# Gated context attention through the product of kv with its own transpose, and the feed-forward two steps sooner

## The diff under test

The scores are computed as x (kv kv^T) and no longer as (x kv) kv^T. The product kvkv (256 x 256 for each batch) is made before the batch's x is there. The row-major kv, its bias add on DVE, the broadcast load of the bias and the intermediate oT are gone. The softmax on the scores stands two offsets sooner, and so does the whole feed-forward, the wide layer's beginning and its end of steps (TAIL = SH - 2).

```diff
 SH = T_LAG + 2
+TAIL = SH - 2
...
-        WIDE_AT = 67 + SH
-        WIDE_FROM = 83 + SH
-        WIDE_READY = 89 + SH
+        WIDE_AT = 67 + TAIL
+        WIDE_FROM = 83 + TAIL
+        WIDE_READY = 89 + TAIL
...
-        LAST_AT = {0: 50 + SH, 4: 20 + SH}
+        LAST_AT = {0: 50 + TAIL, 4: 20 + SH}
...
             def gated_softmax(b, o):            # TensorE
-                if o == 18:
+                if o == 16:
                     bank, n = take("kvT", b)
                     pe.matmul(bank[0:L, 0:S], wk[:, :], cx[:, bs], start=True, stop=True).then_inc(gfull[n], 1)
-                    bank, n = take("kv", b)
-                    for q in range(2):
-                        a = pe.matmul(bank[:, q * L:(q + 1) * L], cx[:, b * S + q * P:b * S + (q + 1) * P], wk[:, :],
-                                      start=True, stop=True)
+                if o == 18:
+                    result(pe, "kvT", b)
+                    bank, n = take("kvkv", b)
+                    for c in range(C):
+                        a = pe.matmul(bank[:, c * S:(c + 1) * S], kvT[:, c * P:(c + 1) * P], kvT[:, :], start=True, stop=True)
                     a.then_inc(gfull[n], 1)
                 if o == 20:
                     pe.wait_ge(x_done[0], b + 1)
                     transpose_batch(X[:, 2 * b:2 * b + 2, :], "x1T", b)
                 if o == 22:
                     result(pe, "x1T", b)
-                    result(pe, "kv", b)
-                    bank, n = take("ctx", b)
-                    for c in range(C):
-                        a = pe.matmul(bank[0:L, 0:S], kv[:, c, :], XT[:, c, bs], start=c == 0, stop=c == 1)
-                    a.then_inc(gfull[n], 1)
-                if o == 24:
-                    result(pe, "ctx", b)
-                    result(pe, "kvT", b)
+                    result(pe, "kvkv", b)
                     bank, n = take("sim", b)
                     for q in range(2):
-                        a = pe.matmul(bank[:, q * D:(q + 1) * D], oT[:, q * P:(q + 1) * P], kvT[:, :], start=True, stop=True)
+                        for c in range(C):
+                            a = pe.matmul(bank[:, q * D:(q + 1) * D], XT[:, c, b * S + q * P:b * S + (q + 1) * P], kvkv[:, c, :],
+                                          start=c == 0, stop=c == 1)
                     a.then_inc(gfull[n], 1)
...
-                        feed_forward(b, o - SH)
+                        feed_forward(b, o - TAIL)
...
             def gated_softmax(b, o):            # ScalarE
-                if o == 19:
+                if o == 17:
...
-                        full(act, "sim", b - 1)
+                        full(act, "kvkv", b - 1)
                     bank, n = full(act, "kvT", b)
                     act.activation(kvT[:, :], bank[0:L, 0:S], ACT.Identity, bias=bk[:, 0:1]).then_inc(gread[n], 1)
+                if o == 19:
+                    if b > 0:
+                        full(act, "sim", b - 1)
+                    bank, n = full(act, "kvkv", b)
+                    act.activation(kvkv[:, :, :], bank[:, :].rearrange("p (c s) -> p c s", c=C), ACT.Copy,
+                                   scale=D ** -0.5).then_inc(gread[n], 1)
                 if o == 23:
-                    bank, n = full(act, "ctx", b)
-                    act.activation(oT[:, :], bank[0:L, 0:S], ACT.Copy, scale=D ** -0.5).then_inc(gread[n], 1)
-                if o == 25:
...
                     act.activation(z[:, :, :], bank[:, :].rearrange("p (t d) -> p t d", t=2), ACT.Copy).then_inc(gread[n], 1)
-                if o == 28:
+                if o == 26:
...
             def gated_softmax(b, o):            # VectorE
-                if o == 19:
-                    if b > 0:
-                        full(dve, "ctx", b - 1)
-                    bank, n = full(dve, "kv", b)
-                    dve.tensor_tensor(kv[:, :, :], bank[:, 0:2 * L].rearrange("p (t d) -> p t d", d=L),
-                                      bkb[:, :].unsqueeze(1).broadcast_to([P, 2, L]), ALU.add).then_inc(gread[n], 1)
...
-                if o == 26:
+                if o == 24:
                     result(dve, "sim", b)
...
-                if o == 27:
+                if o == 25:
...
-                if o == 29:
+                if o == 27:
...
-                if o == 30:
+                if o == 28:
                     ln_apply(1, b)
...
-                        feed_forward(b, o)
+                        feed_forward(b, o + SH - TAIL)
```

More of the change, by code:

```diff
@@ L140, in build @@
         bk = sb("bk", [L, 1])
-        bkb = sb("bkb", [P, L])
         gam = sb("gam", [P, D])
@@ L144, in build @@
         kvT = sb("kvT", [L, S])
-        kv = sb("kv", [P, 2, L])
-        oT = sb("oT", [L, S])
+        kvkv = sb("kvkv", [P, 2, S])
         z = sb("z", [P, 2, D])
@@ L623, in fill_tail @@
                         pe.wait_ge(n_out.sem, n_out.done(2 * B - 1))
-                    times = 0 if any(f_unit(o - SH, 41) is not None for b, o in tasks(sub, s)) else 2
+                    times = 0 if any(f_unit(o - TAIL, 41) is not None for b, o in tasks(sub, s)) else 2
                 elif sub == 4 and 0 <= s < T_LAG:
@@ L1139, in _ @@
             load(bk[:, :], t["bk"].rearrange("(l o) -> l o", o=1), "a0")
-            load(bkb[:, :], t["bk"].partition_broadcast(P), "x1")
             load(gam[:, :], t["gamma"].partition_broadcast(P), "x1")
@@ L1280, in background @@
                                            ALU.add).then_inc(x_biased, 1)
-                    if sub == 0 and o == 52 + SH and stop > 3:
+                    if sub == 0 and o == 52 + TAIL and stop > 3:
                         low_activations(0, b, xt_wide)
@@ L1288, in background @@
                     if sub == 0 and stop > 1:
-                        if o == 26:
+                        if o == 24:
                             pool.wait_ge(x1_step, 8 * b + 3)
                             pool.tensor_tensor(xrs[:, :], xve[:, :], mhalf[:, 0:2], ALU.pow).then_inc(x1_rstd, 1)
-                        if o == 29:
+                        if o == 27:
                             ln_root(1, b)
                     if sub == 0 and stop > 2:
-                        if o == 31:
+                        if o == 29:
                             pool.wait_ge(f_step, 10 * b + 3)
                             pool.tensor_tensor(frs[:, :], fve[:, :], mhalf[:, 0:2], ALU.pow).then_inc(f_rstd, 1)
-                        if o == 48:
+                        if o == 46:
                             ln_root(2, b)
@@ L1751, in add_out @@
                     dve.wait_ge(ld["a0"], 64)
-                    dve.wait_ge(ld["x1"], 48)
+                    dve.wait_ge(ld["x1"], 32)
                 bank, n = full(dve, "out", sub, b)
```

## What the kernel has to compute

```python
def _L0_xattn_ref(p, k_v, W_k, b_k, ln_gamma, ln_beta):
    kv = k_v @ W_k.T + b_k
    out = jnp.einsum('bij,bjd->bid', p, kv)
    scale = IMAGE_DIMS ** (-0.5)
    sim = jnp.einsum('bid,bjd->bij', out, kv) * scale
    mu = jnp.mean(sim, axis=-1, keepdims=True)
    var = jnp.var(sim, axis=-1, keepdims=True)
    sim = (sim - mu) * jax.lax.rsqrt(var + EPS) * ln_gamma + ln_beta
    attn = jax.nn.softmax(sim, axis=-1)
    return attn
...
x = _layernorm(x + _L0_attn_ref(x, ...))
x = _layernorm(x + _L0_xattn_ref(x, ctx_512, ...))
x = _layernorm(x + _L0_ffn_ref(x, ...))
x = _layernorm(x + _L1_attn_ref(x, ...))
...
```

## Baseline

| what | before |
|---|---|
| median of 3 runs | 780.44 us (778.26 to 788.36) |
| the profiled execution: its time, its span | 774.09 us, 772.1 us |
| PE busy | 693.7 us, 90% |
| PE weight loads | 537.5 us, 70% |
| DVE busy | 435.6 us, 56% |
| ACT busy | 279.9 us, 36% |
| POOL busy | 190.6 us, 25% |
| PE in 140 to 170 us | 24.12 us busy of 30, granted clock 0.89 |
| PE in 200 to 230 us | 27.13 us busy of 30, granted clock 1.00 |

### One profiled run, no edit

One profiled execution on the slowest core, in us unless ns is written; L12 is line 12 of the kernel. 1 busy time (PEld: TensorE's weight loads), 2 busy tenths in 40 slices (PEclk: granted clock), 3 DMA queues, 4 the chain that ended last, 5 costly groups with the idle time before them and its releaser, 6 DMA issues. The chain is left out here.

```text
span 772.1 us, 13123 instructions
## 1 busy us (share of the span) xinstructions
PE 693.7 (90%) x4630; PEld 537.5 (70%) x4630; DVE 435.6 (56%) x955; ACT 279.9 (36%) x639; POOL 190.6 (25%) x226
## 2 busy tenths in 40 slices
PE   8789988698899999998999998799897999999992
PEld 6346654465476888887898797544554688888882
DVE  1243567748663644564554556444652377777777
ACT  4013644945515351460361243103344422222220
POOL 4011101303211431450351232230011124433421
PEclk9888999989999999999999999997998999999997
DMA  6995720002120101010020020642430001111101
GB/s 199 199 326 146 185 42 2 1 2 81 42 76 1 28 12 35 28 40 7 1 78 0 0 43 1 155 133 44 82 84 2 1 22 41 61 41 41 57 4 54
DMA packets 36894, 46.27 MB, mean 60 GB/s; under 512 B 4336, under 2 KB 28784, under 8 KB 36848
## 3 DMA queue, kind: packets, MB, share of 16 engines
q1 hardware_dynamic: 36336, 45.52, 21.8%
q10 hardware_dynamic: 512, 0.13, 0.1%
HBM read 31.81 MB, written 13.63 MB: 59 GB/s over the span
## 5 line engine op out<-in xcount | busy, mean ns | idle before, releaser
L1673 DVE TENSOR_REDUCE nmx<-pS 128x4 f32<-128x1024 f32 (+1 forms) x48 | 58.7, 1223 | 99.4 <-PE pS L538 99.4
L1386 ACT ACTIVATE pbuf<-pTO 128x1024 f32<-128x1024 f32 x48 | 49.1, 1023 | 109.3 <-PE pTO L558 109.3
L1223 POOL TENSOR_TENSOR pbuf<-pbuf,rinv 128x512 f32<-128x512 f32 x48 | 49.9, 1040 | 149.3 <-DVE rinv L1716 149.3
L1376 ACT ACTIVATE pbuf<-pS,nmax 128x128 f32<-128x128 f32 (+1 forms) x128 | 52.3, 417 | 91.7 <-DVE nmax L1710 91.5
L1229 POOL TENSOR_TENSOR rstd<-veps,mhalf 128x2 f32<-128x2 f32 x24 | 16.7, 697 | 213.1 <-DVE veps L1738 213.1
L1506 ACT ACTIVATE sg<-pS 128x512 f32<-128x512 f32 x34 | 20.3, 597 | 103.9 <-PE pTO L795 52.6
L993 PEld LDWEIGHTS pG<-wr,hid 128*128 128x128 f32 x408 | 53.2, 191 | 5.0 <-issue 2.5
L993 PE MATMUL pG<-wr,hid 128*128 128x256 f32 x408 | 54.4, 283 | 2.2 <-DVE X L2082 2.2
L2082 DVE SCALAR_TENSOR_TENSOR X<-pG,cwe,X 128x256 f32<-128x256 f32 x136 | 56.2, 475 | 0.0
L795 PE MATMUL pS<-XTr,wr 128*128 128x512 f32 x204 | 54.2, 402 | 0.0
L945 PE MATMUL pG<-stk,qr 128*128 128x512 f32 x192 | 51.5, 407 | 2.2 <-DVE X L2004 2.2
(11 more groups left out here) (209 smaller groups left out, 1445.7 us busy)
## 6 DMA issues: line engine op xcount, KB each, us to landing
stk<-qk_stacks SPq DMA_DIRECT2D x64, 192.0 KB, 4.4
wqkv<-in_wexp SPq DMA_DIRECT2D x17, 384.0 KB, 3.0
qk_stacks<-kr SPq DMA_DIRECT2D x8, 512.0 KB, 3.1
qk_stacks<-qr SPq DMA_DIRECT2D x8, 512.0 KB, 5.0
ww<-in_wwide SPq DMA_DIRECT2D x8, 512.0 KB, 3.6
qk_stacks<-kr SPq DMA_DIRECT2D x8, 256.0 KB, 2.2
qk_stacks<-qr SPq DMA_DIRECT2D x8, 256.0 KB, 3.6
X<-in_x SPq DMA_DIRECT2D x4, 256.0 KB, 3.0
```

The costliest lines, as they stand in the source:

```text
L1223: pool.tensor_tensor(v, v, rinv[:, u % N_P, 0:n].unsqueeze(2).broadcast_to(list(v.shape)), ALU.mult).then_inc(normed.sem, 1)
L1376: e = act.activation(dst[:, h, :], src[:, h, :], ACT.Exp, bias=nmax[:, u % N_P, h:h + 1], accum_out=rsum[:, u % N_P, h:h + 1])
L1386: act.activation(pexp[:, n % N_E, :, :], pTT[:, :, :], ACT.Exp).then_inc(n_exp.sem, 1)
L1673: dve.reduce_max(dst, pSS[:, :, :].rearrange("p e (h k) -> p e h k", h=4 if kind == "first" else 2), AX.X, negate=True).then_inc(n_max.sem, 1)
```

## On the chip

Faster: a run takes 1.1% less time than it did.

With the change the kernel takes 769.95 us (median of 4 runs, 764.97 to 772.85); before it took 780.47 us (778.26 to 788.36, with one run more than at the prediction). The medians are 10.5 us apart. The ratio, which is not formed from these two medians, is 0.9891 with a 95% interval of 0.9844 to 0.9938: 8.5 us faster, with 4.8 to 12.2 us inside the interval.

What follows compares the result with a forecast made beforehand. PE was taken to set the pace where the change acts. Slack of two steps, -1.0 us, filled waits, -1.0, and added PE work, +0.2, made about -2 us: 778.5 us, range 769 to 786 us.

Steps and rivals of the forecast that it cites:

- the case given 0.92: Whole kernel: time within 2% of the kernel before; faster by over 2% was given 0.05, slower by over 2% 0.03.
- Its two gains: 1.0 us from the slack of two steps taken out behind step 64, and 1 us from waits filled before it.
- two steps give back only their slack: Step 64's filler to the wide layer's first score: work stays, so two steps save 2 x 0.5 = 1.0 us.
- Earlier batches may fill some of PE's waits: Before step 64: the shorter latency may let earlier batches fill some of PE's waits, put at 1 us.
- PE's own work grows by 0.2 us a batch: Row-major kv, ctx and old scores go, kvkv and new scores come: 0.2 us more, mostly where PE work isn't pressing.
- The strongest way to slower: Feed-forward waits for pr as long again in three more batches, 3 x 3.4 us, ending at about 789 us; no own chance.
- The other rival: All the tail is a chain of latencies, so two steps give back the full 4.2 us; no own chance.

## Review

### Why the prediction was right about the way, and too small

The time, 769.95 us, lay in the forecast range of 769 to 786 us, at its fast end, and within 2% of the kernel before was the case given 0.92; but the forecast of 778.5 us meant 2 us, and the kernel gained 8.5 us by the ratio (4.8 to 12.2). What the forecast had right is where the change acts. Its two gains were each too small, and about half of the measured gain is the granted clock, for which its sum had no term.

The main cause of the gain that is the change's own is the tail of the first feed-forward, from the last turned scores of the first attention (step 59) to the wide layer's first score: 85.8, 85.4, 87.0 and 85.2 us in four profiles of programs with the old tail, 81.4, 81.2, 81.4 and 80.2 us in four with the change. That is 4.8 us in the mean, and the steps just ahead of it (46 to 59) kept their 39 us.

The rest is the clock that the executions were granted. Each has its mean granted clock on record. In the executions that the ratios count, the mean is 0.960 for the kernel before (50 executions) and 0.973 with the change (8). At a clock of 0.968 the kernel before took 771.58 and 771.80 us and the change 767.29 us. A straight line through all 58, with one slope for the clock and one step for the change, puts the change at 4.7 us at the same clock (standard error 0.7), and 0.01 of the clock at 6.0 us (0.4). This is an estimate, but it agrees with the tail's 4.8 us, and so do two more pairs of kernels: with more filler in the second attention of both, 4.0 us (0.4), and with one filler matmul less in the kernel before and one more in the change, 4.8 us (1.2). So of the 8.5 us some 4 to 5 us are the change, and the rest goes with the clock.

- **PE sets the pace in the tail; two steps give back only their slack, 1.0 us.** The direction was right and the size too small. The slack is the filler (matmuls without a reader, which keep PE busy), 1.2 us less, and PE's waits, 1.4 us less (7.5 to 6.0 us in the tail): 2.6 us in all, where the forecast had averaged slack over all 34 steps and taken two average steps. It had counted 3.4 us of waits in these 34 steps, where there were 5.8 us; that alone would have made its 1.0 us into 1.1. Of the waits, those for pr, the product of the feed-forward's two halves, hardly fell (4.7 to 4.5 us in the longest two); gone are small ones, such as 0.4 us for the row-major kv, which the change takes out, and 0.4 us for the normalised x.
- **Earlier batches may fill some of PE's waits ahead of step 64, worth 1 us.** The mechanism was right, the term mis-sized: one of the first batch's down-projection units, 1.9 us of PE work, and four transposes of pr for it, about 0.6 us, moved from behind step 59 into steps 46 to 59, and these got no longer. With the feed-forward left where it was and only the scores and the softmax moved, there was nothing of it: from step 46 to the wide layer's first score 128.0 us against 125.3. With the feed-forward sooner and the wide layer where it was, 124.0 us; with both, 120.8. The filler, the waits and this work together are some 5 us; 3.4 us at 1.2 GHz in the tail of the first profile with the change took a part of it back there, and the one profile of the change with a tail wholly at 2.4 GHz has the shortest, 80.2 us.
- **PE's own work grows by 0.2 us a batch.** It held: kvkv cost 1.1 us and the new scores 1.9 us, as read from matmuls of the same shapes.
- **The strongest way to slower, feed-forward waiting for pr again in three more batches, +10 us.** It did not come: the two longest waits for pr behind step 59 were 2.8 and 1.9 us before and 2.8 and 1.7 us after.
- **The other rival, a tail that is all latency, -4.2 us.** Its number is close to the tail's 4.8 us, but not its reason: PE stayed 93% busy there (75.3 of 81.4 us), and what it gained is counted above.
- **What the sum had no term for: the granted clock.** The instructions of the second narrow attention, which comes behind the wide layer, are the same in both kernels. It took 78.2 us in both profiles of the kernel before, with the granted clock at 1.2 GHz for 10.2 us of it, and 73.5 and 76.6 us in the two profiles of the change. With one filler matmul of about 0.2 us taken out of the kernel before, and nothing else, it took 73.5 us too, and the kernel was 3.3 us faster (ratio 0.9958, 0.9926 to 0.9989), while at the same clock it differed by only 0.4 us (0.5). So a part of the measured 8.5 us is time that the kernel before loses at a place which it could leave without the change. That the measured time lies at the fast end of the range, and not in its middle, is luck as far as the forecast goes.

The first attention's steps 0 to 46 show the clock's part too. They took 93.9 to 100.0 us in profiles of programs without the change and 94.7 to 103.9 us with it, and their length went with their granted clock and not with the change: 94.7 us at 0.92 and 97.7 us at 0.90 without it, 94.7 us at 0.93 and 97.3 us at 0.90 with it. Why the clock fell at the same place of the second attention in both profiles of the kernel before, and whether the change or only a shift in time is what raised the clock, stays open: with 0.2 us less work the fall was gone from the one kernel, and with 0.2 us more it did not come in the other.

The Trainium skill, in the page "TensorE: Matmul & The Clock Gate", section "Part 1: The HAM clock gate", says that the moments at which the clock changes are not tied to the start of a kernel, so that one kernel shows different cold stretches from run to run. The first attention agrees: in two executions of the kernel before, steps 0 to 46 took 94.7 us at a granted clock of 0.92 and 100.0 us at 0.86. The second attention of the kernel before doesn't show it: there the fall came 25.7 and 25.8 us behind the first score.

### What to carry to other kernels

When a pipeline's step is taken out, don't price it by the mean slack of the steps: look which units cross the border into a stretch with waits, because those are paid in full. Cut both traces into stages at marks that both have, with the granted clock beside each; a stage with the same instructions and another length isn't the change's doing until an experiment that shifts it alone has said so. And time a change of 1% in a kernel with clock falls by many executions, and compare them at the same granted clock: one execution of the full change can be 761 or 779 us, and 8.5 us of measured gain were 4 to 5 us at the same clock.

### What the runs showed of the hardware

The granted clock fell where PE was seldom idle: in the 4 us ahead of the fall at 524.4 us, in the second attention of the kernel before, PE was busy for 3.3 us and its longest wait was 0.4 us. A stretch at 1.2 GHz cost there 4.7 us for 10.2 us; behind the second attention 6.8 us of it cost 2.4 us (30.8 against 28.4). Over whole executions of the two kernels it cost about 0.4 us for each us at 1.2 GHz, an estimate from the 58 times and mean clocks. With 18 filler matmuls more in the second attention no fall came, and it took 76.5 us against 73.5; but none came either with one matmul of about 0.2 us less, some 280 us ahead of that place, so that filler held the clock up isn't shown. That one matmul less made the kernel 3.3 us faster, nearly all of it by a higher clock.
